# First key/value weight pieces, second query weights and the final additions moved to other places in a fused attention and feed-forward kernel

## What was changed

Three things move; no operation is added or taken out. The four quarters of the first key/value weights, made in units 124 to 127, are made in units 122 to 125. The split of the second query weights goes ahead of the last heads' split, on ScalarE and on VectorE, and so ahead of the denominators. In the last stage the input and the bias are added to the scaled feed-forward result while the product is not yet there, and the product is added last, straight into the output tile; before, the product was added first.

```diff
--- before.py
+++ after.py
@@ -884,9 +884,9 @@
                     peer_scale(PEER[2][u])
                 if u in PEER[3]:
                     peer_turn(PEER[3][u])
-                if u >= 124:
-                    prep_add(0, u - 124)
-                    prep_low(0, u - 124)
+                if 122 <= u < 126:
+                    prep_add(0, u - 122)
+                    prep_low(0, u - 122)
                 if u == 125:
 
                     for th in range(2):
@@ -980,6 +980,7 @@
                 if tt == NTT - 2:
                     w_low(0)
             kv_low(pend)
+            w_low(1)
             heads_low(3)
             e.drain()
 
@@ -1007,7 +1008,6 @@
                 e.wait_ge(s_ah, f + 1)
                 e.tensor_tensor(atl[:, g, t], att[f % 2][:], ath[:, g, t], ALU.subtract).then_inc(s_al, 1)
 
-            w_low(1)
             for f in range(32):
                 e.wait_ge(s_qh, f + 1)
                 e.scalar_tensor_tensor(ql[f % 3][:], pb[f % 3][:], 0.0, qh[f % 3][:],
@@ -1031,13 +1031,12 @@
                     e.wait_ge(s_qe, 32 + f)
                 e.tensor_tensor(ft[:], fa[f % 3][:], rsr[:, th, :], ALU.mult)
                 e.drain()
-                e.wait_ge(s_qp, 32 + f + 1)
-                e.tensor_tensor(ft[:], pb[(32 + f) % 3][:], ft[:], ALU.add)
+                e.scalar_tensor_tensor(ft[:], ft[:], bp[:, o:o + 1], fx[f % 3][:], ALU.add, ALU.add)
                 e.drain()
                 if f >= 3:
                     e.wait_ge(s_out[f % 3], 16 * (f // 3))
-                e.scalar_tensor_tensor(fo[f % 3][:], ft[:], bp[:, o:o + 1], fx[f % 3][:],
-                                       ALU.add, ALU.add).then_inc(s_qe, 1)
+                e.wait_ge(s_qp, 32 + f + 1)
+                e.tensor_tensor(fo[f % 3][:], pb[(32 + f) % 3][:], ft[:], ALU.add).then_inc(s_qe, 1)
                 if th == 1 and 18 + o < 32:
                     w_low(18 + o)
 
@@ -1153,8 +1152,8 @@
                 else:
                     for k in range(4):
                         copy_out(32 * (u // 16) + 4 * (u % 16 - 8) + k)
-                if u >= 124:
-                    prep_high(0, u - 124)
+                if 122 <= u < 126:
+                    prep_high(0, u - 122)
                 if u == 126:
                     for th in range(2):
                         e.wait_ge(s_msv, th + 1)
@@ -1205,8 +1204,8 @@
                 e.wait_ge(s_at, f + 1)
                 e.copy(ath[:, g, t], att[f % 2][:]).then_inc(s_ah, 1)
 
+            w_high(1)
             heads_high(3)
-            w_high(1)
             for f in range(32):
                 e.wait_ge(s_qp, f + 1)
                 if f >= 3:
```

## What the kernel has to compute

```python
xn = layernorm(x)                                   # over the last axis

# attention, 64 heads of 32
q, k, v = split(xn @ w_qkv.T)                       # C = 2048 each
q, k = relu(q), relu(k)
vk  = einsum('bhen,bhdn->bhed', pad(v, 1.0), k)     # v with a row of ones below
out = einsum('bhed,bhdn->bhen', vk, q)
out = out[:, :, :-1] / (out[:, :, -1:] + 1e-15)
attn = out.reshape(...) @ w_proj.T + b_proj

# feed-forward, hidden 8192
w1, w2 = ternary(W_fc, 64), ternary(W_proj, 64)     # per group of 64: mean of |w| times -1, 0 or 1
h   = square(relu(xn @ w1.T))
ffn = rms_norm(h) @ w2.T

y = x + attn + ffn
```

## The kernel as it stood

| | |
|---|---|
| time, median of 3 runs (lowest to highest) | 4028.74 us (3782.0 to 4098.15) |
| the profiled execution: its time, span of its slowest core | 3780.07 us, 3778.3 us |
| spans of the 8 cores in it | 3775.0 to 3778.3 us |
| TensorE (PE) busy, matmuls | 3712.7 us, 98% |
| VectorE (DVE) busy | 2485.9 us, 66% |
| GpSimd (POOL) busy | 932.8 us, 25% |
| ScalarE (ACT) busy | 879.8 us, 23% |
| chain that ended last | PE 95%, DVE 2%, DVE queue 1%, ACT 1%, issue 1% |
| DMA over the span | 422.82 MB, mean 112 GB/s |

### Profiler output for the unedited kernel

One profiled execution on the slowest core, in us unless ns is written; L12 is line 12 of the kernel. 1 busy time (PEld: TensorE's weight loads), 2 busy tenths in 40 slices (PEclk: granted clock), 3 DMA queues, 4 the chain that ended last, 5 costly groups with the idle time before them and its releaser, 6 DMA issues.

```text
span 3778.3 us, 48224 instructions; the slowest of 8 cores (3775.0 to 3778.3 us)
## 1 busy us (share of the span) xinstructions
PE 3712.7 (98%) x17764; PEld 1717.1 (45%) x17764; DVE 2485.9 (66%) x2732; ACT 879.8 (23%) x1459; POOL 932.8 (25%) x886
## 2 busy tenths in 40 slices
PE   4999999999999999999999999999999999999999
PEld 3444444444444444444444444444444444444444
DVE  7999989999999999999343343344444346565332
ACT  4312323232322323232211211211211211111000
POOL 0423334246676766654100000000000000000000
PEclk8999999999999999999999999999999999999999
DMA  7442675938567493756734324323332421113342
GB/s 192 78 112 53 103 118 101 156 79 139 96 124 133 79 171 64 140 95 124 172 112 156 112 90 165 125 104 142 134 112 89 141 94 45 45 45 106 120 132 77
DMA packets 135046, 422.82 MB, mean 112 GB/s; under 512 B 10784, under 2 KB 43552, under 8 KB 119456
## 3 DMA queue, kind: packets, MB, share of 16 engines
q0 software_dynamic: 60160, 201.35, 27.3%
q1 hardware_dynamic: 74656, 218.39, 18.4%
HBM read 377.76 MB, written 109.05 MB: 129 GB/s over the span
## 4 chain that ended last, share of the span: by engine, by line
PE 95%; DVE 2%; DVEq 1%; ACT 1%; issue 1%; DMA 0%; POOL 0%; ACTq 0%; POOLq 0%
PE pb L583 11%; PE pb L584 11%; PE pb L566 11%; PE pb L567 11%; PE pb L653 10%; PE pb L654 10%; PE pb L655 10%; PE pb L695 6%; PE pb L696 6%; PE pb L697 6%; DVEq L786 1%; PE pb L631 0%; PE pb L543 0%; PE pb L632 0%; PE pb L633 0%
## 5 line engine op out<-in xcount | busy, mean ns | idle before, releaser
L566 PE MATMUL pb<-xnh,trn 128*128 128x512 bf16 x2048 | 778.3, 380 | 5.6 <-DVE xnl L730 5.0
L567 PE MATMUL pb<-xnl,trn 128*128 128x512 bf16 x2048 | 778.0, 380 | 0.0
L583 PE MATMUL pb<-hh,trn 128*128 128x512 bf16 x2048 | 776.2, 379 | 0.6 <-POOL hl L429 0.6
L584 PE MATMUL pb<-hl,trn 128*128 128x512 bf16 x2048 | 776.2, 379 | 0.0
L653 PE MATMUL pb<-wo,xo 128*128 128x512 bf16 x1792 | 679.8, 379 | 3.3 <-DVE wo L844 3.3
L654 PE MATMUL pb<-wo,xo 128*128 128x512 bf16 x1792 | 679.7, 379 | 0.0
L655 PE MATMUL pb<-wo,xo 128*128 128x512 bf16 x1792 | 679.7, 379 | 0.0
L784 DVE TENSOR_REDUCE s<-raw 128x256 f32<-128x2048 bf16 (+1 forms) x128 | 472.1, 3689 | 27.0 <-DVE trn L810 16.0
L566 PEld LDWEIGHTS pb<-xnh,trn 128*128 128x128 bf16 x2048 | 201.5, 98 | 248.1 <-issue 8.9
L583 PEld LDWEIGHTS pb<-hh,trn 128*128 128x128 bf16 x2048 | 200.9, 98 | 241.9 <-issue 1.3
L567 PEld LDWEIGHTS pb<-xnl,trn 128*128 128x128 bf16 x2048 | 200.7, 98 | 241.7 <-issue 2.0
(11 more groups left out here) (141 smaller groups left out, 4856.0 us busy)
## 6 DMA issues: line engine op xcount, KB each, us to landing
xo<-xop SPq DMA_DIRECT2D x56, 2048.0 KB, 9.2
acc<-stg POOLq DMA_DIRECT2D x256, 256.0 KB, 6.8
raw<-w1d POOLq DMA_DIRECT2D x64, 512.0 KB, 8.1
raw<-w2d POOLq DMA_DIRECT2D x64, 512.0 KB, 6.3
wr<-wkv POOLq DMA_DIRECT2D x16, 2048.0 KB, 9.5
wqr<-wqd POOLq DMA_DIRECT2D x32, 1024.0 KB, 6.1
bgx<-xop SPq DMA_DIRECT2D x16, 1024.0 KB, 13.7
xop<-bgo SPq DMA_DIRECT2D x16, 1024.0 KB, 6.4
```

Source lines behind the costliest of these rows:

```text
L566: e.matmul(pb[n % 3][:], w[:, k, :], xnh[:, k, t], start=(k == 0), stop=False)
L567: r = e.matmul(pb[n % 3][:], w[:, k, :], xnl[:, k, t], start=False, stop=(k == 15))
L583: e.matmul(pb[3 + k % 4][:], lhs, hh[:, j, t], start=(j == 0), stop=False)
L584: r = e.matmul(pb[3 + k % 4][:], lhs, hl[:, j, t], start=False, stop=(j == 7))
```

## A guess before measuring

The prediction took TensorE, busy for 98% of the span, to set the time. Its terms, 3.3 + 4.7 + 3.5 + 0.8 = 12.3 us off the profiled 3780.1 us, gave 3768 us, range 3758 to 4090 us.

## Measured

The edit hardly moved the run time (-0.33%).

The changed kernel takes 3770.45 us (median of 9 runs) where the kernel before takes 3782.27 us (median of 9 runs, those made beside it among them): a ratio of 0.9967, 95% interval 0.9955 to 0.9979, or 12.5 us less. In some executions of either kernel the cores of a die show a lower mean clock and the time is longer (up to 4098.15 us before and 4519.3 us after); the ratio leaves those out. The profiled execution took 3767.25 us against 3780.07 us.

What follows compares the result with a forecast made beforehand.

Steps and rivals of the forecast that it cites:

- The gaps close: TensorE's waits for the first key/value weights (3.3 us) and the second query weights (4.7 us) should both close.
- The clock comes back: Matmuls slowed by a lower clock behind both gaps: about 1.4 and 1.7 + 0.4 us, some 3.5 us back.
- The tail: At the end, one of two VectorE operations behind the last product moves ahead of it: 0.8 us less.
- The rival: In four units ScalarE waits for VectorE over early quarters and TensorE finds its banks full: about 3792 us.

## Afterwards

### Why the prediction was right

The main cause: TensorE lost two idle gaps and the stretches at half clock that each left behind. This kernel is bound by TensorE, busy for 98% of the span, and of the 12.9 us by which the two profiled spans differ, 4.79 us come at the start of the key/value products, 7.03 us at the third query product, and 0.97 us behind the last product.

- **The gaps close.** The prediction took from the waits 3.3 us for the first weights of the key/value products and 4.7 us for the second query weights. Neither wait is in the trace after: the first weights are ready at 1827.9 us, some 24 us before TensorE takes them up (the prediction had one unit, 13.8 us), and the second at 3066.2 us, some 10 us before the second query product ends. With the earlier weight pieces alone the kernel ran at 0.9987 of the time before (interval 0.9977 to 0.9998), and with the earlier split alone at 0.9981 (0.9969 to 0.9994); the timelines of the two put 4.78 and 7.03 us on the two places. The timeline gave 3.26 us of idle time for the first gap, but that counts from the end of a matmul shown as 0.38 us long, while the next could have begun 0.22 us after its start: from 1852.26 to 1855.90 us it is 3.64 us start to start, against 0.22 in the trace after, so the gap cost 3.42 us. The second cost likewise 4.67 + 0.16 = 4.83 us. The terms were right to 4%, a little low.

- **The clock comes back.** The prediction put 3.5 us on the matmuls behind the gaps, by their number in slices of 5 us: 1.4 us behind the first and 2.1 behind the second. (By its own count, 25 in 5.00 us, the first is 4.10 - 13 x 0.20 = 1.5 us, not 1.4.) The traces of before and after have 1.37 and 2.19. After TensorE had stood idle for 3.3 and 4.7 us, the granted clock was 0.66 in the mean of the 5 us with the first gap's end and 0.50 in those with the second's, where it had been 1.00; behind both, two matmuls began 0.43 us apart instead of 0.22, the lower level, 1.2 of 2.4 GHz. That idleness was the cause was only argued then. It is shown now: with the weights as late as before, but 12 and 19 matmuls that nobody reads put into the gaps, the clock stayed at 1.00, and the two products behind them took 1.37 and 2.21 us less, 3.6 us together. The Trainium skill, in "TensorE: Matmul & The Clock Gate", section "What's actually happening", states that the throttled state is the default and that activity releases it. This case's trace agrees, with 0.66 and 0.50 behind the gaps and 1.00 where they were filled. That the sizes came out so well is in part luck: what the slow matmuls cost differs from core to core and from run to run, 1.3 to 2.9 us behind a gap of the same length, and the prediction read it from the very core and execution that are compared here.

- **The tail.** One of the two VectorE operations behind the last product moved ahead of it. The prediction had 0.8 us, the distance of the two; measured from that product's result to the end of the span were 0.97 us less in the changed kernel and 0.9 us less with this part alone. As a timed run this part can't be told from nothing (0.9996, interval 0.9984 to 1.0009); the trace alone shows it.

- **What was to go wrong didn't.** The rival, at about 3792 us, was that ScalarE, in its order, would wait for VectorE with the early pieces in four units, copy products out late and fill TensorE's banks. The first half came about, in two units. ScalarE in the trace of the kernel after (start us, us, operation, idle before):

```profile
1788.48 1.04 ACT L1118 CAST wo<-wr 128x1024 bf16<-128x1024 f32 x1 [6.00 <-DVEq L834]
1789.43 1.07 ACT L1099 COPY stg<-pb 128x512 f32<-128x512 f32 x2
...
1801.92 1.04 ACT L1118 CAST wo<-wr 128x1024 bf16<-128x1024 f32 x1 [5.62 <-DVEq L834]
```

  It stood 6.00 and 5.62 us for VectorE, which was still at the last two ternary tiles (the prediction named the third-last and the last); after the first wait it had two copies to do at once, after the second one. But a product takes 3.45 us and four banks take turns, so two late copies don't reach TensorE: the trace has no wait of TensorE between 1780 and 1856 us.

- **The sum.** 3.42 + 1.37 at the first place, 4.83 + 2.19 at the second (4.57 us for 11 matmul distances before, where 11 of 0.216 take 2.38) and 0.97 at the end make 12.8 us. The prediction's 3.3 + 4.7 + 3.5 + 0.8 made 12.3, and the timed ratio makes 12.5. Taken off the profiled execution of before, 3780.1 us, the 12.3 gave 3768; the profiled execution after took 3767.25, and the timed median is 3770.45 against 3782.27. The range, up to 4090 us, came from the scatter of the timed runs and tests nothing of the mechanism; the terms do. The three parts run alone (0.13%, 0.19% and 0.04%) add up to 0.36%, within the interval of the whole change (0.21 to 0.45%). The two gaps lie some 1230 us apart with no wait of TensorE between them, and from the second to the end there is only the 1.4 us wait at the first output product, the same in both, so what one part gains isn't given back to a wait further on. It can change the cost of a later gap all the same: with the weight pieces alone, the lead of 4.78 us shrank to 4.28 behind the second gap, where the slow matmuls cost 2.7 us instead of 2.2.

### What to carry to other kernels

In a kernel bound by TensorE, list its waits and look at the granted clock right behind each: a gap costs its length, and then, if the clock fell, some of it again (here 1.4 us on 3.4, and 2.2 on 4.8). Where late work stands in an in-order engine behind other work that isn't urgent, move it ahead: the order alone gave 12.5 us here. Where it can't come sooner, matmuls that nobody reads can hold the clock up, as they did in both gaps here (3.6 us). Judge changes of some tenths of a per cent by the same events in two timelines, since the timed runs of a part of 0.9 us say nothing.

### What the runs showed of the hardware

The price of a gap isn't fixed by its length. Over the same 20 us, core 4 and core 7 of one execution of the kernel before, with equal waits (3.3 and 4.7 us), had these clocks (us, busy (matmuls), granted clock, DMA share, GB/s). Core 4:

```profile
1850.00:1870.00 20.00, 17.18 (x67) 0.83 0.73 229
3078.00:3098.00 20.00, 15.33 (x66) 0.91 0.31 105
```

Core 7:

```profile
1850.00:1870.00 20.00, 16.74 (x72) 0.91 0.83 239
3078.00:3098.00 20.00, 15.33 (x62) 0.83 0.30 105
```

Behind the shorter gap core 4 has the lower mean clock (0.83 against 0.91), behind the longer one core 7 has. Added up by how much each distance between matmuls exceeded 0.216 us, core 4 lost 2.9 us behind the first gap and 1.3 behind the second, core 7 1.4 and 2.2. With the weight pieces alone made sooner, four cores lost 1.3 to 1.6 us behind the second gap and four 2.7 to 2.9, at the same 4.7 us. What decides between them is open: no run here varied only the time at which a gap begins.
